# Window attention on one core: query and key products in four tiles, maxima scores in crossed tiles, denominators and numerators in two halves

### What is the reference?

```python
def _mhsa(x, w_qkv, b_qkv, w_o, b_o, mask):
    qkv = x @ w_qkv + b_qkv
    q, k, v = jnp.split(qkv, 3, axis=-1)          # each to (B, S, NH, hd), S = 64, NH = 8, hd = 8
    ...
    scores = jnp.einsum('bqhd,bkhd->bhqk', q, k) / jnp.sqrt(jnp.float32(hd))
    if mask is not None:
        scores = scores + mask[:, None, :, :]
    attn = jax.nn.softmax(scores, axis=-1)
    out = jnp.einsum('bhqk,bkhd->bqhd', attn, v).reshape(B, S, D)
    return out @ w_o + b_o
y = _mhsa(_window_partition(x), w_qkv, b_qkv, w_o, b_o, None)
ys = jnp.roll(_window_reverse(y), shift=(-SH, -SW), axis=(1, 2))
ys = _mhsa(_window_partition(ys), w_qkv, b_qkv, w_o, b_o, mask)
```

### What was edited?

Queries and keys are each computed as two 64x64 products, keys with the two image halves exchanged in the partitions of a bank of their own; ScalarE exchanges them back in two copies of 64 partitions. The maxima scores write the opposite half of the PSUM partitions, and their matmuls are issued between the score and shift matmuls; their masks come ahead of the products. The key mask on GpSimd (kbd), the denominators, the reciprocals and the weighted values are done in two halves. Values move from unit a to unit b, behind the projection. The denominators lie in two banks, one of them shared with the maxima scores, which adds waits.

```diff
--- before.py
+++ after.py
@@ -157,11 +157,12 @@
         st_both, s_both = (ctx.enter_context(nc.psum_tensor(n, [128, 2, 512], f32)) for n in ("st_both", "s_both"))
         bank = [st_both[:, 0, :], st_both[:, 1, :], s_both[:, 0, :], s_both[:, 1, :]]
         bank += [ctx.enter_context(nc.psum_tensor(f"bank{i}", [128, 512], f32)) for i in range(4, 8)]
-        qk_ps = bank[4]
+        q_ps, k_ps = bank[4][:, 0:TOK], bank[5][:, TOK:2 * TOK]
         hc_ps = [bank[i][:] for i in (0, 1, 2, 3, 7)]
-        y_ps, v_ps = bank[5][:, 0:TOK], bank[5][:, TOK:2 * TOK]
+        y_ps, v_ps = bank[5][:, 0:TOK], bank[4][:, TOK:2 * TOK]
         num_ps = bank[6][:, 0:TOK]
-        den_ps, maxT_ps = bank[7][:, 0:TOK], bank[2][:, 0:WTOK]
+        den_ps = bank[7][:, 0:2 * WTOK], bank[3][:, 0:2 * WTOK]
+        maxT_ps = bank[2][:, 0:WTOK]
 
 
         consts_in, perms_in = sem("consts_in"), sem("perms_in")
@@ -203,6 +204,7 @@
         st_win = st_both[:].rearrange("p s (w h q) -> p s w h q", w=2, h=QH)
         s_win = s_both[:].rearrange("p s (w h k) -> p s w h k", w=2, h=QH)
         rows_of = (slice(0, 64), slice(64, 128))
+        other_rows = rows_of[::-1]
         quad = [slice(i * ROWS, (i + 1) * ROWS) for i in range(QUADS)]
         kbd_v = {l: kbd[l].rearrange("p (h t) -> p h t", h=QH) for l in LAYERS}
         by_head = lambda t: t[:, None, :].broadcast_to([128, QH, TOK])
@@ -292,9 +294,12 @@
 
                 l, n = a
                 if live(l, n):
-                    pool.wait_ge(k_sb[l], n + 1)
+                    pool.wait_ge(k_sb[l], 2 * n + 2)
                     wait(pool, s_done[l], n * 2)
-                    nc.gpsimd.tensor_tensor(kbd_v[l], by_head(kT[l]), head_only, ALU.mult).then_inc(k_bd[l], 1)
+                    for v in range(2):
+                        half = slice(v * 2 * WTOK, (v + 1) * 2 * WTOK)
+                        nc.gpsimd.tensor_tensor(kbd_v[l][:, :, half], by_head(kT[l])[:, :, half],
+                                                head_only[:, :, half], ALU.mult).then_inc(k_bd[l], 1)
                     pool.wait_ge(q_sb[l], n + 1)
                     wait(pool, st_done[l], n * 2)
                     nc.gpsimd.tensor_tensor(qbd_v[l], by_head(qT[l]), head_only, ALU.mult).then_inc(q_bd[l], 1)
@@ -376,14 +381,15 @@
 
             def q_k(l, n):
                 act.wait_ge(qk_done[l], n + 1)
-                q, k = qk_ps[:, 0:TOK], qk_ps[:, TOK:2 * TOK]
-                wait(act, k_bd[l], n)
+                wait(act, k_bd[l], 2 * n)
                 wait(act, st_done[l], 2 * n)
-                act.activation(kT[l][:], k, ACT.Identity, bias=V["bk"]).then_inc(k_sb[l], 1)
+                for rows, source in zip(rows_of, other_rows):
+                    act.activation(kT[l][rows, :], k_ps[source, :], ACT.Identity,
+                                   bias=V["bk"][rows, :]).then_inc(k_sb[l], 1)
                 wait(act, s_done[l], 2 * n)
-                act.activation(q_b[l], q, ACT.Identity, bias=bq_scaled[:], scale=SCALE).then_inc(qb_sb[l], 1)
+                act.activation(q_b[l], q_ps, ACT.Identity, bias=bq_scaled[:], scale=SCALE).then_inc(qb_sb[l], 1)
                 wait(act, q_bd[l], n)
-                act.activation(qT[l][:], q, ACT.Identity, bias=bq_scaled[:], scale=SCALE).then_inc(q_sb[l], 1)
+                act.activation(qT[l][:], q_ps, ACT.Identity, bias=bq_scaled[:], scale=SCALE).then_inc(q_sb[l], 1)
 
             def values(l, n):
                 act.wait_ge(v_done[l], n + 1)
@@ -394,16 +400,17 @@
                     to = bass.AP(to.tensor, to.offset + g * HD, [to.ap[0], [64, NWIN * 4], [48, 2], [1, HD]])
                     act.activation(to, src, ACT.Copy).then_inc(v_sb[l], 1)
 
-            def slot(d, c, a, **_):
+            def slot(d, c, b, a):
                 if live(*c):
                     exp(*c, 0)
                 if live(*d) and d[0] == 1:
                     layer2_input(d[1])
+                if live(*b):
+                    values(*b)
                 if live(*c):
                     exp(*c, 1)
                 if live(*a):
                     q_k(*a)
-                    values(*a)
             all_slots(slot)
 
 
@@ -537,16 +544,16 @@
                                         s_both[:].rearrange("p s (c k) -> p s c k", k=WTOK), AX.X, ALU.max,
                                         negate=True).then_inc(max_done[l], 1)
 
-            def denominator(l, n):
-                dve.wait_ge(den_done[l], n + 1)
+            def denominator(l, n, v):
+                dve.wait_ge(den_done[l], 2 * n + v + 1)
                 wait_unit(dve, oT_done, before(l, n))
-                nc.vector.reciprocal(rden[:], den_ps).then_inc(rden_done[l], 1)
+                nc.vector.reciprocal(rden[:, v * 2 * WTOK:(v + 1) * 2 * WTOK], den_ps[v]).then_inc(rden_done[l], 1)
 
             def outputs(l, n):
 
                 dve.wait_ge(num_done[l], n + 1)
                 wait_unit(dve, y_done, before(l, n))
-                dve.wait_ge(rden_done[l], n + 1)
+                dve.wait_ge(rden_done[l], 2 * n + 2)
                 nc.vector.tensor_tensor(oT[:], num_ps, rden[:], ALU.mult).then_inc(oT_done[l], 1)
 
             def max_rows(l, n, c):
@@ -564,9 +571,12 @@
                     add_residual(d[1])
                 if live(*b):
                     maxima(*b, 1)
+                if live(*c):
+                    denominator(*c, 0)
+                    denominator(*c, 1)
+                if live(*b):
                     max_rows(*b, c)
                 if live(*c):
-                    denominator(*c)
                     outputs(*c)
             dve.wait_ge(zeroed, 1)
             all_slots(slot)
@@ -693,59 +703,101 @@
                           start=True, stop=True)
             last.then_inc(prep_pe, 1)
 
-            def maxima_scores(l, n, v):
+            def maxima_banks(l, n, v, d):
                 if v == 1:
                     wait(pe, max_done[l], 2 * n + 1)
                 else:
                     wait_unit(pe, max_done, before(l, n), per=2)
                     wait_unit(pe, max_bd_done, before(l, n))
-                    wait(pe, k_bd[l], n + 1)
+                    wait_unit(pe, rden_done, d, per=2)
+
+            def maxima_mask(l, n, v, par):
+                w = 2 * v + par
+                if l == 2 and w > 0:
+                    for i in range(QUADS):
+                        mm(s_win[other_rows[i // 2], i % 2, par], region[quad[i], w, :],
+                           other[quad[i], w, None, :].broadcast_to([ROWS, QH, WTOK]), start=par == 0 or v == 0,
+                           stop=False)
+
+            def maxima_product(l, n, v, par):
+                if par == 0:
+                    wait(pe, k_bd[l], 2 * n + v + 1)
                     wait(pe, qb_sb[l], n + 1)
-                for par in range(2):
-                    w = 2 * v + par
-                    at_w = slice(w * WTOK, (w + 1) * WTOK)
-                    for i in range(QUADS):
-                        last = mm(s_win[rows_of[i // 2], i % 2, par], q_b[l][quad[i], at_w],
-                                  kbd_v[l][quad[i], :, at_w], start=par == 0, stop=l == 1 and par == 1)
-                if l == 2:
-                    for par in range(1 - v, 2):
-                        w = 2 * v + par
-                        for i in range(QUADS):
-                            last = mm(s_win[rows_of[i // 2], i % 2, par], region[quad[i], w, :],
-                                      other[quad[i], w, None, :].broadcast_to([ROWS, QH, WTOK]), start=False,
-                                      stop=par == 1)
-                last.then_inc(s_done[l], 1)
-
-            def scores(l, n, v):
+                at_w = slice((2 * v + par) * WTOK, (2 * v + par + 1) * WTOK)
+                for i in range(QUADS):
+                    last = mm(s_win[other_rows[i // 2], i % 2, par], q_b[l][quad[i], at_w],
+                              kbd_v[l][quad[i], :, at_w], start=l == 1 and par == 0, stop=par == 1)
+                if par == 1:
+                    last.then_inc(s_done[l], 1)
+
+            def scores_wait(l, n, v):
                 if v == 1:
                     wait(pe, exp_done[l], 2 * n + 1)
                 else:
                     wait_unit(pe, exp_done, before(l, n), per=2)
                     wait(pe, q_bd[l], n + 1)
-                    wait(pe, k_sb[l], n + 1)
-                for par in range(2):
-                    at_w = slice((2 * v + par) * WTOK, (2 * v + par + 1) * WTOK)
-                    for i in range(QUADS):
-                        mm(st_win[rows_of[i // 2], i % 2, par], kT[l][quad[i], at_w], qbd_v[l][quad[i], :, at_w],
-                           start=par == 0, stop=False)
-                if l == 2 and v == 1:
+                    wait(pe, k_sb[l], 2 * n + 2)
+
+            def score_product(l, n, v, par):
+                at_w = slice((2 * v + par) * WTOK, (2 * v + par + 1) * WTOK)
+                for i in range(QUADS):
```

(121 more changed lines are left out.)

### What did one profiled run look like?

One profiled execution on the slowest core, in us unless ns is written; L12 is line 12 of the kernel. 1 busy time (PEld: TensorE's weight loads), 2 busy tenths in 40 slices (PEclk: granted clock), 3 DMA queues, 4 the chain that ended last, 5 costly groups with the idle time before them and its releaser, 6 DMA issues.

```text
span 427.8 us, 14590 instructions
## 1 busy us (share of the span) xinstructions
PE 371.9 (87%) x6492; PEld 247.7 (58%) x6492; DVE 275.8 (64%) x420; ACT 194.8 (46%) x375; POOL 158.1 (37%) x95
## 2 busy tenths in 40 slices
PE   5995789999999999999999999999659998719991
PEld 4773346666766766766766666665343676304670
DVE  1453266777776876876876876864349699982462
ACT  1125345465466456456455555554128876002230
POOL 2004054553543644634535535433000466012551
PEclk9996799999999999999999999999658999956996
DMA  8200000000000000000000000000000000000123
GB/s 235 104 0 2 0 2 4 3 3 3 3 3 3 6 2 3 3 3 3 3 4 3 4 3 3 3 3 3 2 2 1 0 2 0 0 0 2 44 63 91
DMA packets 9213, 6.63 MB, mean 15 GB/s; under 512 B 576, under 2 KB 8896, under 8 KB 9152
## 3 DMA queue, kind: packets, MB, share of 16 engines
q1 hardware_dynamic: 9152, 5.71, 4.6%
HBM read 3.61 MB, written 2.10 MB: 13 GB/s over the span
## 4 chain that ended last, share of the span: by engine, by line
PE 73%; ACT 11%; DVE 10%; issue 2%; DMA 1%; SPq 1%; POOL 0%; DVEq 0%; ACTq 0%
PE st_both L729 16%; ACT arena L363 8%; PE bank L778 8%; PE bank L768 7%; PE bank L795 5%; PE bank L785 5%; PE st_both L680 4%; PE st_both L739 4%; PE bank L786 3%; PE s_both L685 2%; DVE lam_r L630 2%; DVE arena L628 2%; PE s_both L708 2%; PE st_both L896 2%; DVE neg_max L536 2%
## 5 line engine op out<-in xcount | busy, mean ns | idle before, releaser
L297 POOL TENSOR_TENSOR arena<-kT,mat 128x1024 bf16<-128x1024 f32 x32 | 60.6, 1895 | 145.3 <-ACT kT L382 145.3
L536 DVE TENSOR_REDUCE neg_max<-s_both 128x16 bf16<-128x1024 f32 x64 | 78.4, 1224 | 40.0 <-PE s_both L708 33.3
L363 ACT ACTIVATE arena<-st_both 128x1024 f32<-128x1024 f32 x64 | 65.6, 1024 | 63.8 <-PE st_both L739 63.8
L729 PE MATMUL st_both<-arena,kT 32*64 32x256 f32 x1024 | 72.6, 399 | 8.0 <-ACT arena L363 6.2
L543 DVE RECIPROCAL rden<-bank 128x256 f32<-128x256 f32 x32 | 56.0, 1749 | 21.0 <-PE bank L778 21.0
L300 POOL TENSOR_TENSOR arena<-qT,mat 128x1024 f32<-128x1024 f32 x32 | 60.7, 1896 | 0.0
L729 PEld LDWEIGHTS st_both<-arena,kT 32*64 32x64 f32 x1024 | 33.5, 134 | 28.6 <-ACT arena L363 16.9
L395 ACT ACTIVATE arena<-bank 64x256 f32<-64x256 f32 x64 | 24.2, 378 | 51.5 <-PE bank L768 50.7
L778 PE MATMUL bank<-arena,mat 128*32 128x256 f32 x512 | 36.0, 401 | 1.9 <-ACT arena L363 1.8
L768 PE MATMUL bank<-arena 128*32 128x64 f32 x2048 | 36.1, 223 | 0.0
L313 POOL COPY inp_b<-inp_r 128x512 f32<-128x512 f32 x8 | 17.5, 2182 | 46.8 <-DVE inp_r L606 46.8
(11 more groups left out here) (137 smaller groups left out, 592.0 us busy)
## 6 DMA issues: line engine op xcount, KB each, us to landing
gate<-x SPq DMA_DIRECT2D x8, 256.0 KB, 5.2
out<-o_sb SPq DMA_DIRECT2D x32, 64.0 KB
mat<-mats SPq DMA_DIRECT2D x1, 676.0 KB, 5.2
inp_b<-bmats SPq DMA_DIRECT2D x1, 672.0 KB, 6.4
mat<-mats SPq DMA_DIRECT2D x1, 128.0 KB, 2.2
vec<-vecs SPq DMA_DIRECT2D x1, 5.0 KB, 5.4
```

What stands on the lines that cost most here:

```text
L297: nc.gpsimd.tensor_tensor(kbd_v[l], by_head(kT[l]), head_only, ALU.mult).then_inc(k_bd[l], 1)
L363: act.activation(P_row[:, v], st_both[:], ACT.Exp).then_inc(exp_done[l], 1)
L536: nc.vector.tensor_reduce(neg_max[:, :, v * 2 * QH:(v + 1) * 2 * QH], s_both[:].rearrange("p s (c k) -> p s c k", k=WTOK), AX.X, ALU.max, ...
L729: mm(st_win[rows_of[i // 2], i % 2, par], kT[l][quad[i], at_w], qbd_v[l][quad[i], :, at_w], start=par == 0, stop=False)
```

### What were the times without the change?

| | |
|---|---|
| median of 3 runs | 430.02 us |
| profiled execution, its own time | 430.04 us |
| its span in the profile | 427.8 us |
| PE busy | 371.9 us (87%) |
| DVE busy | 275.8 us (64%) |
| ACT busy | 194.8 us (46%) |
| POOL busy | 158.1 us (37%) |
| chain that ended last | PE 73%, ACT 11%, DVE 10% |

### What did the forecast say?

TensorE bounds the 7.95 us slot; its savings of about 1.3 us leave 6.6 us, but VectorE's loop holds 7.1 us. So 0.85 us times 32, less a little at the ends, is 27 us: 403 us, range 392 to 417.

### What happened to the run time?

The kernel now needs 7.1% less time.

The changed kernel takes 395.89 us (median of 4 runs, 394.8 to 397.8); the kernel before, with one more run beside it, 427.02 us. The ratio is 0.9292 with a 95% interval of 0.9231 to 0.9354: faster by 31 us by the medians, or 7%. The profiled execution took 395.29 us, its span is 393.5 us against 427.8.

The account below looks back on a forecast made before the run.

Parts of the forecast that it names:

- Queries and keys in four tiles: Attention slot, TensorE: query and key products, 0.63 + 0.43 us, as four 64x64 tiles side by side take about half, minus 0.5 us.
- Maxima scores in crossed tiles: Attention slot, TensorE: maxima products and layer-2 masks move to idle array halves, minus 0.4 us (layer 1), up to 0.7 (layer 2).
- The waits for the exponential: Attention slot, TensorE: two waits exposing 1.03 us of ScalarE get filled by values and half the denominators and numerators, minus 0.3 us.
- VectorE's loop: Attention slot: from row maxima round to row maxima again about 6.9 us, with added ScalarE waiting 7.1 us a slot.
- the sum for TensorE: Attention slot: savings on TensorE's path total about 1.3 us, leaving a TensorE slot of 6.6 us.
- The mis-sized term: Whole attention loop: 0.85 us less a slot, times 32, less a little at the ends, gives 27 us.
- ScalarE's second key copy and later value copy: Attention slot, ScalarE: longer key copy and later value copy add some waiting to the 6.9 us loop, taken as 7.1 us.
- The other side: Attention loop: crossed tiles don't overlap, VectorE's loop closes at about 8 us, nothing won, 431 us; within 2% had chance 0.10.

### Why was the prediction right?

**The main cause** of the gain (31 us by the medians, 28.7 us against the 424.59 us that the kernel before took in 13 later executions) is TensorE working on more tiles at a time, in a loop that TensorE bounds (15.50 us busy of 15.90 us in two slots before, 13.67 of 13.84 after). With the maxima scores put back into the tiles of the scores the changed kernel took 409.52 us, 13.6 us more than its 395.89 us. With queries and keys as 128x128 products it took 409.38 us, once a collision that this edit brought was moved away (in 422.78 us, the layer-1 input on VectorE lasted 2.11 us beside a GpSimd instruction, and 0.40 us when it was issued behind the first maxima). With both undone it took 423.20 us against 424.59 us for the kernel before beside it. In both of these kernels the layer-1 input stood behind the first maxima, which alone made the changed kernel 4.2 us slower (400.07 us). The tiles are thus worth 23 us (against 400.07 us) to 27 us (against 395.89 us).

**Queries and keys in four tiles** were forecast at 0.5 us a slot. On TensorE's path they went from 1.06 to 0.59 us. With 128x128 products put back the kernel took 9.3 to 13.5 us more, 0.3 to 0.4 us a slot (against the changed kernel with and without the late input). The Trainium skill, in "TensorEngine Tiling (Array Packing)", section "Theoretical Speedup", has up to 2x for a small dimension of at most 64. The trace agrees: with 128x128 products in the new order the two took 0.63 + 0.43 = 1.06 us to the next matmul, in four tiles 0.59 us, 1.8 times less.

**Maxima scores in crossed tiles** were forecast at 0.4 us in layer 1 and up to 0.7 us in layer 2. Put back into the tiles of the scores, a slot lasts 7.49 us instead of 7.06 us on the mean, and a regular one 7.47 instead of 6.92 us, 0.55 us. Part by part, crossing saves 0.43 us in the second scores of a layer-2 unit (1.67 to 1.24 us, four pieces of 0.11 us) and 0.27 us in the first scores (1.85 to 1.58 us), 0.70 us together; in layer 1 it is 0.16 and 0.23 us, 0.39 us together. The sizes are those forecast.

**The waits for the exponential** were forecast at 0.3 us a slot, from two waits. Only one was there. Before, the projection with the wait behind it took 0.86 us in one slot and 0.97 us in the other, and went to 0.66 and 0.63 us, 0.27 us a slot. The second exponential was over 0.37 and 0.15 us before the weights of the denominators were loaded, after 0.33 us of idle time both times, so it cost nothing. And the new order took back what it gave: its masks and products behind the first half of the scores wait for the row maxima on VectorE, and with both tile changes undone the slot is 7.96 us, beside the 7.90 us of before. With the maxima scores alone put back into their old tiles, the first scores take 1.85 and 1.78 us, where the kernel before took 1.57 and 1.46 us: 0.28 and 0.32 us more, which crossing then hides for the most part. The forecast had this wait in VectorE's loop and not in the sum for TensorE, which is why a regular slot is 6.9 us and not the 6.6 us forecast for TensorE. With denominators and numerators each in one piece again the kernel took 402.52 us (399.87 to 405.29), 6.6 us more, but its regular pairs of slots took 13.79 us against 13.85 us; the loss lies in more irregular pairs, and its cause is open.

**VectorE's loop** was forecast to hold the slot at 7.1 us, with TensorE alone at 6.6 us. The mean slot was 7.06 us, but that the two figures agree is in part luck. A regular slot is 6.92 us and TensorE is busy for 6.84 us of it, so in these slots TensorE itself is nearly the limit, and the rest of the mean comes from irregular slots (14.05 to 14.87 us for two, in 6 of 12 pairs). One pair holds a layer-1 input of 2.09 us, behind which TensorE waits 0.6 us for a maximum. In two others TensorE stops for 0.24 us inside the projection and for 0.6 us inside the numerators, for no cause that the profile names. How much the row-maxima wait costs by itself was not tried; TensorE idles about 0.1 us there, between the end of the half scores and the next matmul (0.08 and 0.09 us of issue in the chains), and the first mask behind it then takes 0.30 us, where one in the second scores takes 0.10 us.

**The mis-sized term** is the last one, 27 us for 0.85 us times 32 less a little at the ends, taken off 430.02 us. The steady slot gained what was forecast: 7.90 to 7.06 us, 0.84 us, or 20.1 us over 24 slots. Most of the 7 us between the forecast of 403 us and 395.89 us is the starting point: 13 later executions of the kernel before have a median of 424.59 us, and 27 us less is 398 us. The rest is the ends. In the two profiled executions (430.04 and 395.29 us) the spans differ by 34.3 us, of which 5.9 us lie ahead of those 24 slots and 8.1 us between them and the scan block, 14.0 us where the eight other slots at 0.84 us would give 6.7 us. Not all of this need be the change's. At the end of the loop the granted clock was 0.50 before (306.0 to 320.1 us) and 1.00 after (273.5 to 283.5 us): against the same groups in the middle of that kernel's loop, two groups of score products took 1.98 us instead of 1.09 us, the denominators 1.93 instead of 1.07 us, the numerators 1.93 instead of 1.10 us and the projection 1.18 instead of 0.73 us, 3.9 us in all. Whether the change keeps the clock up there, or this one execution of the kernel before had it low, the runs don't show. ScalarE's second key copy and later value copy were expected to add waiting: in one slot of two the weight loads of the query products stand idle 0.26 us for the value copy, with matmuls still in flight, and no ScalarE row stands in the chain of the slot.

**The other side**, crossed tiles that don't overlap and a slot of 8 us, did not come. What came close to it came from an edit not foreseen: with 128x128 products in the new order a slot took 7.92 us, over half of that loss (7.92 against 7.42 us) being the collision.

### What carries over to other kernels?

Where TensorE bounds a stage and its products use half the rows or columns of a tile grid, put independent products into the free halves and alternate their issue; the tile is what pays, and a new order without it paid nothing here. Size it part by part along the stage, and count a new wait that cuts the stream of matmuls as a term of its own (about 0.3 us here). A term that rests on a wait needs the time at which the awaited work ended; what the profile names as the cause of an idle time is not enough. When undoing one part costs twice what its rows say, look for an instruction of another engine that changed its duration before crediting the part.

### What did the hardware show that I had not expected?

A VectorE instruction of 256 columns, SBUF to SBUF (the layer-1 input), ended 0.15 us after the GpSimd instruction that it met. In the kernel before: GpSimd 219.62 + 1.89 = 221.51, VectorE 220.94 + 0.72 = 221.66 us. In the changed kernel the row of GpSimd's key mask and of the input:

```profile
213.04 2.04 POOL L301 TENSOR_TENSOR arena<-kT,mat 128x512 bf16<-128x512 f32 x2 [3.09 <-ACT kT L387]
...
214.57 0.66 DVE L520 TENSOR_SCALAR xn<-arena,rstd,shift 128x256 f32<-128x256 f32 x1
```

213.04 + 2.04 = 215.08, and 214.57 + 0.66 = 215.23 us. Where it began 0.11 us before the end of one GpSimd instruction (219.73 and 219.84 us, in the kernel with 128x128 products), it was not done in the gap and lasted through the next one too: 2.11 us instead of 0.40 us undisturbed, in 13 of its 16 executions. Moving the input behind the first maxima took this out: it lasted 0.40 us, and the kernel went from 422.78 to 409.38 us. The Trainium skill, in "SBUF — State Buffer", section "🔬 SBUF: two separate sides", has a port pair shared by VectorE and GpSimd that one of them holds for a whole instruction while the other blocks. These rows agree: 2.11 us, and 0.66 or 0.72 us, where the input met a GpSimd instruction, 0.40 us where it met none.
